# Where the loads of the decay rows are issued: from SyncE's queue to ScalarE's

### Which function is being tuned?

```python
dA_cs = jnp.cumsum(dt * A, axis=2)
diff = dA_cs[:, :, :, None] - dA_cs[:, :, None, :]
L = jnp.exp(jnp.where(mask, diff, -jnp.inf))
Y = jnp.einsum('bcign,bcjgn,bcijgh,bcjghp->bcighp', Cm, Bm, L, dtx)
...
y = (y + D * x) * silu(z)
out = rmsnorm(y) * norm_w @ W_out
...
for i in range(6):                       # the other branch
    x = gelu(x @ W1[i].T + B1[i]) @ W2[i].T + B2[i] + x
    x = layernorm(x)                     # not after the last
```

### Which lines change?

SyncE's queue keeps the loads of pairs 0 to 2. The load of pair q + 3, for q from 0 to 12, is issued by ScalarE at the end of `decays(q, 1)`, after a wait for ScalarE's own semaphore that the exponentials of pair q have completed. Address, size and buffer of each load stay as they were.

```diff
-    "load_srow": [None, None, 12, 21, 24, 25, 27, 29, 35, 39, 40, 48, 51, 55, 58, 62],
+    "load_srow": [None, None, 12, None, None, None, None, None, None, None, None, None, None, None, None, None],
...
             def load_srow(q):
                 sp.wait_ge(cs_out, 16)
-                if q >= 3:
-                    sp.wait_ge(dec_done, E * (q - 2))
                 sp.dma_start(srow[:, q % 3], cs_dram[:, q:q + 1].rearrange("c o t -> o c t").broadcast_to([P // COPIES, COPIES, E * HPT * TOK])
                              ).then_inc(srow_in[q % 3], 16)
...
                     if hh == HPT - 1:
                         last.then_inc(dec_done, 1)
+                if e == E - 1 and q + 3 < NQ:
+                    act.wait_ge(dec_done, E * (q + 1))
+                    act.dma_start(srow[:, q % 3], cs_dram[:, q + 3:q + 4].rearrange("c o t -> o c t").broadcast_to([P // COPIES, COPIES, E * HPT * TOK])
+                                  ).then_inc(srow_in[q % 3], 16)
```

### Where does the old version spend its time?

The page is one execution under the profiler, slowest core; times in us unless marked ns, Lnnn a source line. Parts: engine busy times, 40 slices in busy tenths (PEclk is TensorE's granted clock), DMA queues, the critical chain, the costliest instruction groups (busy, mean ns, idle before and its releaser), DMA issues.

```text
span 198.5 us, 4158 instructions; the slowest of 8 cores (196.8 to 198.5 us)
## 1 busy us (share of the span) xinstructions
PE 193.4 (97%) x1498; PEld 170.1 (86%) x1498; DVE 148.0 (75%) x293; ACT 160.9 (81%) x322; POOL 151.7 (76%) x148
## 2 busy tenths in 40 slices
PE   7999999999999999999999999999999999999994
PEld 5899899999999976778879999999997766786993
DVE  3655898992677999999597379695389999898013
ACT  2478586779988899999977998879999999968410
POOL 4009377599979967999786976678998957999940
PEclk9999999999999999999999999999999999999999
DMA  4999796699999603989989916663803469900001
GB/s 81 284 330 271 225 306 216 251 229 294 299 321 246 185 0 104 256 236 266 294 291 240 339 46 192 216 182 95 226 0 116 127 146 245 291 10 0 5 0 53
DMA packets 13237, 37.26 MB, mean 188 GB/s; under 512 B 1312, under 2 KB 2592, under 8 KB 12448
## 3 DMA queue, kind: packets, MB, share of 16 engines
q1 hardware_dynamic: 13216, 36.99, 63.7%
HBM read 36.46 MB, written 0.52 MB: 186 GB/s over the span
## 4 chain that ended last, share of the span: by engine, by line
PE 66%; ACT 18%; DVE 9%; issue 4%; DMA 1%; POOL 0%; ACTq 0%; POOLq 0%; DVEq 0%
PE pf L569 14%; PE ph L150 12%; PE pxy L150 9%; PE pz L150 8%; PE po L569 8%; PE pxy L626 7%; ACT dec L843 3%; PE ph L670 3%; ACT L841 3%; PE pt L608 2%; ACT dec L841 2%; DVE xt L968 2%; ACT L817 1%; ACT xt L810 1%; ACT sq L852 1%
## 5 line engine op out<-in xcount | busy, mean ns | idle before, releaser
L441 POOL TENSOR_TENSOR wlo<-wraw,whi 128x512 fp32r<-128x512 f32 x32 | 42.8, 1353 | 23.3 <-DVE whi L959 23.3
L968 DVE SCALAR_TENSOR_TENSOR xt<-pxy,par,xt 128x255 f32<-128x255 f32 (+2 forms) x96 | 38.7, 473 | 8.6 <-ACT xt L810 8.5
L569 PE MATMUL pf<-w2raw,h 128*64 128x256 f32 (+1 forms) x260 | 43.0, 379 | 0.0
L569 PEld LDWEIGHTS pf<-w2raw,h 128*64 128x64 f32 (+1 forms) x260 | 31.6, 161 | 6.8
L841 ACT ACTIVATE dec<-srow,tokpar 128x256 f32<-128x256 f32 x64 | 31.8, 497 | 1.7 <-POOL dec L462 1.6
L569 PE MATMUL po<-oraw,yg 128*64 128x256 f32 (+1 forms) x176 | 30.0, 378 | 0.0
L986 DVE TENSOR_TENSOR dec<-dec,pz 128x768 f32<-128x768 f32 x32 | 29.2, 945 | 0.7 <-ACT dec L843 0.7
L447 POOL TENSOR_TENSOR w1lo<-w1raw,w1hi 128x1024 fp32r<-128x1024 f32 x10 | 23.8, 2389 | 2.7 <-DVE w1hi L965 2.7
L860 ACT ACTIVATE h<-ph,par 128x256 f32<-128x256 f32 x48 | 19.8, 475 | 7.5 <-PE ph L150 5.8
L569 PEld LDWEIGHTS po<-oraw,yg 128*64 128x64 f32 (+1 forms) x176 | 21.4, 161 | 4.8
L843 ACT ACTIVATE dec<-dec,tokpar 128x128 f32<-128x128 f32 x64 | 24.8, 388 | 0.0
(11 more groups left out here) (128 smaller groups left out, 460.5 us busy)
## 6 DMA issues: line engine op xcount, KB each, us to landing
wraw<-w_xz SPq DMA_DIRECT2D x16, 512.0 KB, 7.0
srow<-cs_rows SPq DMA_DIRECT2D x16, 512.0 KB, 6.1
w2raw<-w SPq DMA_DIRECT2D x6, 1024.0 KB, 10.2
w1raw<-w SPq DMA_DIRECT2D x10, 512.0 KB, 7.6
oraw<-w_out SPq DMA_DIRECT2D x16, 257.0 KB, 6.5
lrow<-ln_rows SPq DMA_DIRECT2D x5, 384.0 KB, 7.7
w1raw<-w SPq DMA_DIRECT2D x3, 256.0 KB, 5.6
dec<-w_bcdt SPq DMA_DIRECT2D x1, 384.0 KB, 6.7
```

What stands on the lines that cost most here:

```text
L441: pool.tensor_tensor(wlo[:, q % 2, part], wraw[:, q % 3, part], whi[:, q % 2, part].bitcast(F32), ALU.subtract).then_inc(w_split, 1)
L569: last = pe.matmul(dst[cs], lhs[:, cs], rhs, start=start, stop=stop, skip_group_check=True)
L968: return dve.scalar_tensor_tensor(dst[:, k:TOK], src[:, 0:TOK - k], par[:, p0 + TAPS - 1 - k:p0 + TAPS - k], dst[:, k:TOK], ALU.mult, ALU.add)
```

### How long did it take before?

| | |
|---|---|
| time, median of 3 runs | 200.25 us (199.97 to 201.23) |
| the profiled execution | 200.24 us, span 198.5 us on its slowest core |
| spans of the 8 cores | 196.8 to 198.5 us, granted TensorE clock 1.0 on all |
| TensorE busy | 193.4 us (97%) |
| ScalarE busy | 160.9 us (81%), 322 instructions |
| GpSimd, VectorE busy | 151.7 us (76%), 148.0 us (75%) |
| the 64 exponentials of L841, the 64 of L843 | 31.8 us, 24.8 us |
| chain that ended last | PE 66%, ACT 18%, DVE 9%, issue 4% |
| SyncE's queue at L354, waiting for the exponentials | 35.4 us, 6 times, 12.7 us the longest |
| loads of `srow` | 16 of 512 KB, median 6.1 us from issue to landing |

### What happened to the run time?

New time over old: 1.0312, so slower.

| | before | after |
|---|---|---|
| time, median of 6 runs | 200.18 us | 206.77 us |
| ratio | | 1.0312, 95% interval 1.0285 to 1.0338 |
| the profiled execution, its span on the slowest core | 200.24 us, 198.5 us | 207.03 us, 205.0 us |
| spans of the 8 cores | 196.8 to 198.5 us | 203.3 to 205.0 us |
| DMA queues, share of 16 engines | SyncE's 63.7% | SyncE's 48.3%, ScalarE's 10.7% |

The kernel became 3.1% slower, over 6 us; in the two profiled executions the spans of the single cores grew by 4.8 to 7.4 us. The forecast was 203.1 us, with a range up to 204.9.

A forecast was written before the change was run, and what follows sets the result against it. TensorE was taken to bound most of the span, ScalarE the chain from 130.82 to 171.38 us. Four late issues cost 2.5 to 3.3 us, nine earlier up to 1 us: 203.1 us, range 201.2 to 204.9.

The forecast's parts named there:

- the nine earlier issues: Issues on ScalarE before the last four: TensorE bounds there, ScalarE nearly full from 72 to 100 us; up to 1 us leaks.
- what a unit costs: Each wait and issue on ScalarE: 0.52 to 0.53 us issue plus 0.1 to 0.3 us wait, 0.62 to 0.83 us.
- the late term: Four issues behind exponentials of pairs 9 to 12, where the chain is on ScalarE: 2.5 to 3.3 us, all on the path.
- The upper bound of the wait: Hop on SyncE's queue from exponential end at 164.58 to load issue at 164.89 us: 0.31 us, bounding ScalarE's wait.
- the freed queue brings little: SyncE's queue is off the chain: late rows land no earlier, and earlier weight loads give little; TensorE had its weights.
- The prediction's strongest contrary case: Issue on ScalarE hides or is cheaper, four under 1 us; freed queue trims GpSimd's wait: about 200.4 us; within 1%: 0.27.

### Why was the prediction wrong?

"Delay" below means by how much later than in the kernel before the first exponential of a pair of channel tiles starts, both counted from the first exponential of pair 0, as a median over the 8 cores.

**The main cause.** ScalarE, whose steps stand in a fixed order, loses 0.56 to 0.75 us for each load that it issues. Such a unit is a 0.52 us issue, during which no further activation starts, and a wait for its own last exponential that lets none overlap. Thirteen units are 8.9 us; 6.8 us of delay arrive at pair 13, and the kernel took 206.77 us instead of 200.18. It was shown directly: with 13 waits and 13 tiny loads that nobody uses, and all real loads left where they were, the kernel took 207.39 us (ratio 1.0342, against 1.0312 for the change).

**Wrong: that the nine earlier issues fall where TensorE bounds, so that up to 1 us leaks through.** With those nine alone on ScalarE the time rose by a ratio of 1.0177, to 204.18 us, and the exponentials from pair 10 on came 3.98 us late. This is the step that failed, and it accounts for at least 3 of the 3.7 us by which the forecast missed. Two things stand behind it.

First, the chain of the kernel before stayed on TensorE from 34 to 132 us, and TensorE was shown busy 20.00 of 20 us from 72 to 92. But that figure was 20.00 on the slowest core after the change as well, when the chain of the same window ran through ScalarE from 72.2 us on. The Trainium skill says in "Perfetto Trace Analysis", section "Identifying the Most-Contended Engine", that matmul busy share is no good measure of how near TensorE is to its limit, while for ScalarE occupancy is a fair one. The trace agrees: the number that spoke was ScalarE's 19.52 of 20 us, not TensorE's 20.00. It left 0.48 us idle in a window in which the exponentials of four pairs (2 to 5) end, behind which ScalarE now has four units that sum to 2.7 us.

Second, the idle time that ScalarE had further on (it was busy 17.26 of 20 us from 100 to 120 in the kernel before) gives nothing back once the delay has passed to TensorE. In the changed kernel TensorE was busy only 9.87 of 12 us from 92 to 104, started the next group of products late, and then held the chain itself without a break from 104.05 to 116 us. With the nine early issues alone the delay is 4.21 us at pair 9, 3.98 us at pair 10 and 3.98 us at pair 15.

**What slack there was, was small.** Of the 8.9 us of the whole change about 2.1 never arrive; they are swallowed behind pair 1 (0.7 us), pair 4 (0.4 us), pair 7 (0.5 us), pair 8 (0.4 us) and pair 9 (0.2 us). With the wait moved so that the units sum to 5.1 us, 2.0 us were swallowed again and 3.05 arrived. Eleven bare waits, 1.1 us in all, lost 0.7 us of it on the way: the kernel with them took 200.60 us, ratio 1.0004 with an interval of 0.9982 to 1.0026.

**Right, in part by luck: what a unit costs, and the late term.** The prediction took 0.62 to 0.83 us a unit, 0.52 us for the issue and 0.1 to 0.3 us for the wait; 0.56 to 0.75 us was measured. The upper bound of the wait came from a misread pair of events: the load issued on SyncE's queue at 164.89 us waited for exponentials that ended at 161.82 us, not for the one that ended at 164.58. Where SyncE did stand waiting for the exponentials, its issue followed 0.07 us after them. On ScalarE the wait is 0.03 us, and most of the rest is 0.10 us of overlap lost, which the prediction did not name. Its term for the last four issues, behind pairs 9 to 12, was 2.5 to 3.3 us: with those alone on ScalarE the kernel took 202.76 us against 200.48 (ratio 1.0114), 2.3 us more and so just under the term, and the exponentials of pair 13 came 2.65 us late.

**Right in the outcome, not in the reason: that the freed queue brings little.** The prediction had the late loads issued as soon as their buffer was free, so that the rows could land no earlier. In fact seven of the 13 loads, two of the last four among them, had stood in SyncE's queue 3 to 16 us longer than their buffer needed, and with the change they go at once. But their rows had landed in time before as well, 1.6 to 22 us (medians) ahead of their use. The 35.4 us for which SyncE's queue had waited for exponentials turned into longer waits for other buffers. The prediction's strongest contrary case, an issue that hides behind the activation beside it, has a true core: with the wait moved to the last exponential that reads the rows, the issue ran beside the one after it, and the kernel took 203.32 us. As the change is written the wait forbids it.

### What carries over to other kernels?

A DMA issue is work of the engine whose queue it stands on, though the profile doesn't count it as busy: price it as duration plus the overlap that the wait ahead of it destroys, and compare that with the engine's idle time in each stretch, not with who leads the chain. A delay that an engine with a fixed order of steps passed to a full one was not given back here by idle time further on. The schedule swallowed about 2 us and no more, whether 5.1 or 8.9 us were put in, and 0.7 of 1.1 us, so a cheap probe does not scale. Before a hop is read off two neighbouring events, look up in the code which event the waiting one waits for. If an engine must issue a load, let it wait only for the instruction that frees the buffer and put the issue behind one more instruction.

### What did the runs show of the hardware?

- The issue of a 512 KB load and of an 8 KB load, both to 128 rows, took ScalarE about the same: median 0.52 and 0.55 us. The Trainium skill says in "Perfetto Trace Analysis", section "DMA Instruction — HWDGE (DVE, Sync)", that the profiled window of such an instruction runs until its descriptors are generated and the sequencer is free for the next instruction. The timelines agree: the next activation starts 0.05 us after the issue ends, while the load lands only a median 5.7 us after its issue.
- A wait added behind the exponentials moved the wait for TensorE's result from the activation to ahead of the table load before it. It cost 0.77 and 1.18 us at two places, and made 13 bare waits as dear (ratio 1.0118) as four whole issues (1.0114); without the waits at these two places the ratio was 1.0004. With an issue behind it the added wait went to the issue, and the table load stayed early.
- ScalarE's wait for its own last activation is short: the issue starts 0.03 us (median) after that activation's end, against 0.07 us for SyncE's queue where it stood waiting for the same exponentials (six loads on each of the 8 cores).
